# Key and value loads of an attention stage in smaller, spread pieces, and a shifted expert schedule in its last stage

### Which function is being tuned?

```python
x = x + tanh(g_xattn[0]) * matmul(fake_quant(layernorm(x)), fake_quant(ctx))
x = x + tanh(g_ffn[0]) * (layernorm(x) @ W_base.T + b_base + fourier(masked low-rank update))
# cross attention: 2 batches, 512 queries, 16 heads of 96 in 4 key/value groups,
# keys and values from the 1024 context rows and the 512 latents (1536 in all)
q, k, v = ln @ Wq.T, concat(ctx, ln) @ Wk.T, concat(ctx, ln) @ Wv.T
x = x + tanh(g_xattn[1]) * (softmax(q @ k.T / sqrt(96)) @ v) @ Wo.T
# mixture: 64 experts, top 8; flat = layernorm(x)
scores = softmax(flat @ router_weight.T + router_bias)
w = scores where among the 8 largest of a row, else 0
x = x + tanh(g_ffn[1]) * (flat * sum(w) + w @ expert_bias)
```

### Which lines change?

Keys of the next stage are loaded in nine pieces, not five: each head and packed piece is cut in three blocks of 512 columns. Six units issue them, not four. Values are loaded in three pieces in units 11, 13 and 14, not in one in unit 13. In the last stage the tables of the expert tiles shift by a unit or two, and the 32-row matmuls of a unit are made in that unit alone.

```diff
-        KV_LOAD = {0: 0, 1: 1, 2: 2, 7: 3, 13: 4}
+        K_LOAD = {0: (0,), 1: (1,), 2: (2,), 4: (3, 6), 6: (4, 7), 7: (5, 8)}
+        V_LOAD = {11: 0, 13: 1, 14: 2}
         LAST = NU - UPS
-        STATS4 = {-2: 0, 0: 1, 3: 2, 7: 3, 11: 4, 15: 5}
-        NORM4 = {-1: 0, 1: 1, 4: 2, 8: 3, 12: 4}
-        LOW4 = {0: 0, 2: 1, 5: 2, 9: 3, 13: 4}
-        ROUTE = {2: 0, 4: 1, 7: 2, 11: 3, 15: 4}
-        CHOOSE = {3: 0, 5: 1, 8: 2, 12: 3}
-        CHOOSE_REST = {4: 0, 6: 1, 9: 2, 13: 3}
-        TURN_W = {5: 0, 8: 1, 10: 2, 14: 3}
-        SCALE_X = {5: 0, 8: 1, 10: 2, 14: 3}
+        STATS4 = {-3: 0, -1: 1, 3: 2, 6: 3, 11: 4, 15: 5}
+        NORM4 = {-2: 0, 0: 1, 4: 2, 7: 3, 12: 4}
+        LOW4 = {-1: 0, 1: 1, 5: 2, 8: 3, 13: 4}
+        ROUTE = {2: 0, 5: 1, 8: 2, 11: 3, 15: 4}
+        CHOOSE = {3: 0, 6: 1, 9: 2, 12: 3}
+        CHOOSE_REST = {4: 0, 7: 1, 10: 2, 13: 3}
+        TURN_W = {6: 0, 9: 1, 12: 2, 14: 3}
+        SCALE_X = {6: 0, 9: 1, 12: 2, 14: 3}
         MIX = {7: (0, 0), 8: (0, 1), 9: (1, 0), 12: (1, 1), 13: (2, 0)}
...
         def issue_keys(engine, t, piece):
             g, b = t // B, t % B
-            if piece == 0:
-                src = k_dram[b, :, g * HD:(g + 1) * HD, :].rearrange("h d s -> d h s")
-                engine.dma_start(k_head[0:HD, b, :, :], src).then_inc(k_ld[b], 16)
-            elif piece == 1:
-                src = k_dram[b, HI, g * HD:g * HD + 2 * HP, :].rearrange("(n d) s -> d n s", n=2)
-                engine.dma_start(k_head[HD:P, b, :, :], src).then_inc(k_ld[b], 16)
+            r, cut = piece % 3, slice(piece % 3 * 512, (piece % 3 + 1) * 512)
+            if piece < 3:
+                src = k_dram[b, :, g * HD:(g + 1) * HD, cut].rearrange("h d s -> d h s")
+                engine.dma_start(k_head[0:HD, b, :, cut], src).then_inc(k_ld[b], 16)
+            elif piece < 6:
+                src = k_dram[b, HI, g * HD:g * HD + 2 * HP, cut].rearrange("(n d) s -> d n s", n=2)
+                engine.dma_start(k_head[HD:P, b, :, cut], src).then_inc(k_ld[b], 16)
...
-        def issue_values(engine, t):
+        def issue_values(engine, t, third):
             g, b = t // B, t % B
-            src = v_dram[b, g, :, :, :].rearrange("p s w -> p (s w)")
-            engine.dma_start(v_head[:, b, :, :].rearrange("p s w -> p (s w)"), src).then_inc(v_ld[b], 16)
+            part = slice(third * NS // 3, (third + 1) * NS // 3)
+            src = v_dram[b, g, :, part, :].rearrange("p s w -> p (s w)")
+            engine.dma_start(v_head[:, b, part, :].rearrange("p s w -> p (s w)"), src).then_inc(v_ld[b], 16)
...
-                rest_behind = m < 2 or m % 2 == 0
+                pairs = 2 <= m < LAST
+                rest_behind = m % 2 == 0 or not pairs
...
                 if rest_behind:
                     ins = score_rest(m, False)
-                    if m >= 2:
+                    if pairs:
```

More of the change, by code:

```diff
@@ L334, in issue_keys @@
             g, b = t // B, t % B
-            if piece == 0:
-                src = k_dram[b, :, g * HD:(g + 1) * HD, :].rearrange("h d s -> d h s")
-                engine.dma_start(k_head[0:HD, b, :, :], src).then_inc(k_ld[b], 16)
-            elif piece == 1:
-                src = k_dram[b, HI, g * HD:g * HD + 2 * HP, :].rearrange("(n d) s -> d n s", n=2)
-                engine.dma_start(k_head[HD:P, b, :, :], src).then_inc(k_ld[b], 16)
-            else:
-                r = piece - 2
-                src = k_dram[b, HI, g * HD + 2 * HP:(g + 1) * HD, r * 512:(r + 1) * 512]
+            r, cut = piece % 3, slice(piece % 3 * 512, (piece % 3 + 1) * 512)
[5 more added lines that the diff above has]
+                engine.dma_start(k_head[HD:P, b, :, cut], src).then_inc(k_ld[b], 16)
+            else:
+                src = k_dram[b, HI, g * HD + 2 * HP:(g + 1) * HD, cut]
                 engine.dma_start(k_rest[HP * r:HP * (r + 1), b, :], src).then_inc(k_ld[b], 16)
-        def issue_values(engine, t):
+        def issue_values(engine, t, third):
             g, b = t // B, t % B
-            src = v_dram[b, g, :, :, :].rearrange("p s w -> p (s w)")
-            engine.dma_start(v_head[:, b, :, :].rearrange("p s w -> p (s w)"), src).then_inc(v_ld[b], 16)
+            part = slice(third * NS // 3, (third + 1) * NS // 3)
+            src = v_dram[b, g, :, part, :].rearrange("p s w -> p (s w)")
+            engine.dma_start(v_head[:, b, part, :].rearrange("p s w -> p (s w)"), src).then_inc(v_ld[b], 16)
         block = ctx.enter_context(nc.Block())
@@ L465, in _ @@
             sp.dma_start(bias_rows, bb_d).then_inc(bb_ld, 16)
-            def load_k(t, piece):
-                issue_keys(sp, t, piece)
             def turn(n, i):
@@ L486, in _ @@
                 sp.wait_ge(turned[s], landed(12 + s))
-            for piece in range(2 + NSB):
-                load_k(0, piece)
+            for piece in range(9):
+                issue_keys(sp, 0, piece)
             store_k(1)
@@ L493, in _ @@
             sp.wait_ge(v4_st, 16)
-            issue_values(sp, 0)
+            for third in range(3):
+                issue_values(sp, 0, third)
             ring(0, stage[:, 0, 0:NC * NE], rw_d, w_split, W_WQ0 + 1)
@@ L819, in scores @@
                 if u == 0:
-                    pe.wait_ge(k_ld[b], 5 * use(t, B))
-                rest_behind = m < 2 or m % 2 == 0
+                    pe.wait_ge(k_ld[b], 9 * use(t, B))
+                pairs = 2 <= m < LAST
+                rest_behind = m % 2 == 0 or not pairs
                 if m < G:
@@ L848, in weigh @@
                 if u == 0:
-                    pe.wait_ge(v_ld[b], use(t, B))
+                    pe.wait_ge(v_ld[b], 3 * use(t, B))
                 if m > 0:
@@ L1332, in _ @@
                     wq_hi(CY_G + 1 + t, WQ_SPLIT[u])
-                piece = KV_LOAD.get(u)
-                if piece is not None and t < TS - 1:
-                    if piece < 4:
+                for piece in K_LOAD.get(u, ()):
+                    if t < TS - 1:
                         act.wait_ge(sc_ready, max(UPS * t, 1))
@@ L1338, in _ @@
                             act.wait_ge(k4_st, 64)
[L1339 to L1345, removed]
+                        issue_keys(act, t + 1, piece)
+                if u in V_LOAD and t < TS - 1:
+                    act.wait_ge(pv_ok, max(UPS * t, 1))
+                    if t == 0:
+                        act.wait_ge(v4_st, 48)
+                    issue_values(act, t + 1, V_LOAD[u])
                 if t % 2 == 0 and u in WQ_LOAD and t < TS - 2:
```

### Where does the old version spend its time?

One profiled execution on the slowest core, in us unless ns is written; L12 is line 12 of the kernel. 1 busy time (PEld: TensorE's weight loads), 2 busy tenths in 40 slices (PEclk: granted clock), 3 DMA queues, 4 the chain that ended last, 5 costly groups with the idle time before them and its releaser, 6 DMA issues.

```text
span 1046.7 us, 18642 instructions
## 1 busy us (share of the span) xinstructions
PE 999.7 (96%) x7262; PEld 552.8 (53%) x7262; DVE 643.9 (62%) x1109; ACT 652.1 (62%) x739; POOL 645.0 (62%) x348
## 2 busy tenths in 40 slices
PE   8999999999999999999899999999999999978887
PEld 4555444444554555555555555555555565545543
DVE  6989948754215555655566555665655665657657
ACT  5786535432123778767578766678866677676754
POOL 4477778433000588766678866668866667678661
PEclk9999999999999999999999999999999999999999
DMA  9986664752322999999999999999999999999995
GB/s 337 254 308 213 195 220 131 171 101 43 85 61 86 201 234 216 218 216 178 201 187 203 226 214 186 197 203 208 206 236 199 186 195 189 173 201 176 181 175 158
DMA packets 521179, 198.04 MB, mean 189 GB/s; under 512 B 485876, under 2 KB 503988, under 8 KB 521092
## 3 DMA queue, kind: packets, MB, share of 16 engines
q1 hardware_dynamic: 508932, 175.52, 83.8%
q10 hardware_dynamic: 12160, 21.34, 7.2%
HBM read 59.24 MB, written 13.63 MB: 70 GB/s over the span
## 4 chain that ended last, share of the span: by engine, by line
PE 74%; DMA 9%; SPq 4%; DVE 4%; POOL 4%; ACT 2%; issue 2%; DVEq 0%; POOLq 0%; ACTq 0%
PE ps L575 34%; PE ps L832 11%; PE ps L791 10%; PE ps L855 9%; DMA region_o<-region_y 6%; PE ps L857 5%; SPq L542 2%; PE ps L811 2%; POOL region_y L1826 1%; SPq L548 1%; DVE p_max L1661 1%; PE ps L597 1%; ACT p L1310 1%; DMA ln_t<-stage 1%; POOL x_res L1826 1%
## 5 line engine op out<-in xcount | busy, mean ns | idle before, releaser
L1826 POOL TENSOR_TENSOR region_y<-p,region_b 128x1536 f16<-128x1536 f32 x128 | 397.1, 3103 | 256.3 <-ACT region_b L1029 227.1
L1310 ACT ACTIVATE p<-ps,p_max 128x1536 f32<-128x1536 f32 x128 | 196.9, 1538 | 134.2 <-DVE p_max L1661 134.0
L1661 DVE TENSOR_REDUCE p_max<-ps 128x1 f32<-128x1536 f32 x128 | 224.7, 1755 | 72.6 <-PE ps L811 41.5
L855 PE MATMUL ps<-region_q,region_c 128*128 128x192 f16 x1536 | 207.7, 246 | 13.5 <-DMA region_o<-region_y 9.0
L1029 ACT ACTIVATE region_b<-p 128x1536 f16<-128x1536 f32 x128 | 189.7, 1482 | 49.2 <-DMA region_c<-region_b 41.1
L857 PE MATMUL ps<-region_q,region_o 128*128 128x96 f16 x1536 | 202.3, 206 | 0.0
L832 PE MATMUL ps<-region_q,region_c 128*128 128x512 f16 x768 | 186.6, 379 | 3.8 <-DMA region_q<-region_q 2.7
L855 PEld LDWEIGHTS ps<-region_q,region_c 128*128 128x128 f16 x1536 | 150.2, 98 | 38.3 <-issue 20.2
L857 PEld LDWEIGHTS ps<-region_q,region_o 128*128 128x128 f16 x1536 | 150.3, 98 | 10.9
L575 PE MATMUL ps<-region_w,region_q 128*128 128x512 f16 x576 | 137.3, 384 | 3.0 <-issue 1.9
L791 PE MATMUL ps<-ln_t,region_w 128*128 128x512 f16 x576 | 131.5, 379 | 0.0
(11 more groups left out here) (163 smaller groups left out, 1208.9 us busy)
## 6 DMA issues: line engine op xcount, KB each, us to landing
stage<-ctx_in SPq DMA_DIRECT2D x16, 512.0 KB, 4.9
stage<-ctx_t_in SPq DMA_DIRECT2D x15, 512.0 KB, 8.7
stage<-wo_in ACTq DMA_DIRECT2D x16, 384.0 KB, 4.3
k_scratch<-region_o SPq DMA_DIRECT2D x12, 384.0 KB, 6.7
stage<-wq_in ACTq DMA_DIRECT2D x12, 384.0 KB, 3.9
x_res<-x_in SPq DMA_DIRECT2D x8, 512.0 KB, 8.8
stage<-ft_in SPq DMA_DIRECT2D x8, 512.0 KB, 5.1
stage<-wb_in SPq DMA_DIRECT2D x8, 512.0 KB, 5.3
```

The source lines that it names most:

```text
L855: nc.tensor.matmul(bank(6, VW), pt_hi[:, m % PT, i, :], v_head[:, b, i, :], start=i == 0, stop=False, skip_group_check=True)
L1310: nc.scalar.activation(p32[:, m % 2, :], rows, ACT.Exp, bias=p_max[:, m % 4:m % 4 + 1], accum_out=den[:, m % 4:m % 4 + 1]).then_inc(e32_ok, 1)
L1661: nc.vector.reduce_max(p_max[:, m % 4:m % 4 + 1], rows, axis=AX, negate=True).then_inc(max_ok, 1)
L1826: return nc.gpsimd.tensor_tensor(out, a, b, op)
```

### How long did it take before?

| what | value |
|---|---|
| time, median of 3 | 1047.84 us (1047.26 to 1051.36) |
| profiled execution: time / span | 1048.55 us / 1046.7 us |
| TensorE busy | 999.7 us, 96% |
| ScalarE, VectorE, GpSimd busy | 652.1, 643.9, 645.0 us, 62% each |
| granted TensorE clock, mean | 0.996 |
| DMA | 198.04 MB, 521179 packets, mean 189 GB/s |
| chain that ended last | TensorE 74%, DMA 9% |

### What happened to the run time?

The edit saved 1.3% of the run time.

The changed kernel takes 1034.04 us (median of 4, 1032.14 to 1038.07) against 1047.55 us for the kernel before in the same comparison: ratio 0.9867, 95% interval 0.9837 to 0.9898. That is 13.9 us by the ratio, more than twice the 6 us that was forecast. The profiled execution took 1035.88 us, its span is 1034.1 us.

What follows compares the result with a forecast made beforehand. TensorE was taken to set the pace in the eight attention stages, copies close behind, losing time in short waits. 4 + 3.4 + 1.5 - 3, about 6 us less than 1047.84, gave 1042 us, range 1036 to 1048.5.

Steps and rivals of the forecast that it cites:

- the term for the loads: Attention stages: with key and value loads in thirds, about half of TensorE's 9.0 us low-transpose waits go, 4 us gained.
- put the delay down to the key load: Weight transposes of 6.73 and 8.54 us, the latter read as crossing a stage border where the key load begins.
- the router's wait for its transposed tile: Last stage: of 6.1 us in three waits, the 3.4 us one goes; tile 4 keeps most of the 2.7 us.
- 1.5 us for the 32-row matmuls: Last stage: unpaired, their 4.0 us wait for the exponent falls away; counted 1.5 us, as ScalarE and VectorE are close behind.
- the mix right behind its turned weights: Unit 9: a mix directly following its turned weights, one of the costs counted together at 3 us.
- The 3 us set against the gain: Costs together: more 32-row/full matmul changes, unit 9's mix, six more ScalarE issues per stage, smaller packets; 3 us, no row.
- the forecast's rival of 1054 us: Seven stages: added ScalarE issues cost 8 us, transposes queue behind one another so no transpose wait goes; slower given 0.10.

### Why was the prediction wrong?

The direction was right, and so was the place, waits behind DMA transposes. The forecast was 1042 us with 1036 us as the lowest likely time; measured were 1034.04 us. The step that failed is the term for the loads: it was put at 4 us, half of the 9.0 us that TensorE waited for the low transpose of the weights. The loads brought about twice that. Of the 13.9 us in all, 4.9 us come with the last stage alone, which leaves 9.0 us, and in the profiled executions stages 1 to 6 became 9.9 us shorter (499.4 to 489.5 us).

The main cause is the pair of undivided loads of 576 KB around each stage border, values in unit 13 and keys in unit 0 of the next stage, some 17 us apart (405.5 and 422.6 us at the first border before). The weight transposes beside them land late (one took 8.54 us, and 4.5 us after the change), and TensorE waits, since the weights have little lead there: from the landing to the matmul that reads them 0.4 us on average for unit 15, against 3.9 us for unit 6. Four profiled kernels issue each of the two loads within one unit, and their stages 1 to 6 took 496.1 to 501.0 us; four spread one load or both over several units, and theirs took 489.5 to 493.3 us. These are single executions, and two of them with the same code in these stages differ by 3.3 us.

For the values the spread is what counts. With the value load alone issued as three pieces in units 11, 13 and 14 the kernel took 1040.95 us against 1048.34 us, a ratio of 0.9902 (0.9870 to 0.9935): 10.3 us by that ratio, 7.4 us by the two medians. With the same three pieces all in unit 13 the ratio was 1.0019, so the smaller pieces alone do nothing. A whole value load in another unit was not run.

The forecast put the delay down to the key load, since an 8.54 us transpose stood at the border where that load begins. That place holds. Worked out from the starts of the units in the two traces, 6.4 of the 9.9 us lie in units 2 and 3 of the six stages (71.0 to 64.6 us together): unit 2 uses the weights of unit 15, whose transposes run beside the key load, and unit 3 follows it. Another 2.2 us lie in unit 15 (31.0 to 28.8 us), which uses the weights of unit 12, transposed beside the value load. With the keys alone in nine spread pieces the kernel took 1044.78 us against 1048.34 us, ratio 0.9948, 5.5 us (3.6 us by the medians); in the execution that was profiled, one of its fastest at 1041.06 us, stages 1 to 6 took 489.7 us, as little as with the whole change.

But beside spread values the spread keys add nothing that the times show: with the key pieces put back into their old units the changed kernel's ratio was 0.9856 (0.9827 to 0.9884), against 0.9867 (0.9837 to 0.9898) for the full change. Values alone and last stage alone multiply to 0.9902 x 0.9953 = 0.9855, which is all of it; keys alone and last stage alone multiply to 0.9948 x 0.9953 = 0.9901. So the gains of keys and values overlap: spreading either takes away most of the loss. Which of the two counts for more stays open. By the times it is the values, but the intervals touch (0.9870 to 0.9935 and 0.9921 to 0.9975); by the profiled stages it is the keys (489.7 against 492.7 us), but 3.0 us is no more than two executions of the same code differ by. How the value load reaches the transpose of unit 15, whose lead was 0.4 us before and 1.0 us with the values spread alone, is argued and not shown: in the kernel before, the transposes of units 13 and 14 between the two took 4.3 and 4.6 us (means of stages 1 to 5), within the 3.9 to 5.3 us of units 0 to 11. Keys cut but not spread, with values as before, were not run.

Why the waits gave 4 us on paper: the forecast halved one row of one list. In stages 1 to 6 that row itself fell from 7.0 to 3.0 us, just the 4 us of the forecast. But TensorE waited there 10.8 us under four names before, and 3.0 us under one after, so 3.8 us more went under other names, and the rest of the 9.9 us stands under no listed wait: in unit 2 of stage 2 a wait listed at 1.68 us lengthened the unit by 1.84 us, and the next unit then waited 0.74 us. The row for the whole span, 9.0 us before and 8.2 us after, hides all this, since other waits of the same name remain or are new in the first and the last stage.

The last stage was forecast at 3.4 us for the router's wait for its transposed tile and 1.5 us for the 32-row matmuls. Alone it gave 1044.00 us against 1048.71 us, ratio 0.9953, 4.9 us (2.9 to 6.9 us by its interval), so the size was about right; that it came out to the very sum is luck, since costs are in the measured number that the forecast kept apart. The router's wait fell from 6.1 to 2.5 us and the wait of the 32-row matmuls for the exponent from 5.2 us to nothing, once they were no longer made for two units at once, both as forecast; what either brought by itself was not measured. And a cost that was forecast is there: the mix right behind its turned weights waits 2.4 us for ScalarE. A turn of weights waits another 2.5 us, which was not forecast.

The 3 us set against the gain for this mix, more issues, smaller packets and changes of matmul shape were an estimate with no row. The wait of the mix is there, inside the last stage's 4.9 us; of the others nothing showed. The kernel with the cut values alone, at once in unit 13, had a ratio of 1.0019 with an interval that reaches to no difference, and with the keys alone in nine pieces, four more issues per stage, the kernel became faster. The ground of the forecast's rival of 1054 us, that the transposes queue behind one another and not behind the loads, is refuted by the run that moved the undivided key loads into units 7 to 10: in stage 1 the transpose of unit 6 then took 8.9 us and that of unit 15 4.7 us, and the time stayed, 1050.21 us, ratio 1.0005.

### What carries over to other kernels?

When DMA engines are busy, as here, with latency-bound work, such as transposes that feed the next matmul, a large prefetch beside them is paid in the lead of that work: spread it over several iterations, and leave enough of them before the next burst for the lead to grow back. In this kernel moving the whole key loads to a calmer place only moved the jam, and cutting the value load without moving its pieces did nothing. To price such a change, take the waits of the affected stages under all names (10.8 us here), and the length of the stages against the best of them (499.4 us against six times 82.0 us, 7.4 us), rather than half of one row for the whole span; 9.9 us were gained. And when two bursts meet, try each alone and both: here the gains did not add.

### What did the runs show of the hardware?

Low transposes of 128 x 1536 two-byte elements took 3.7 us from issue to landing in units 10 and 11 of stage 5, where no load ran beside them, and 6.3 to 9.0 us in unit 15 of stages 1 to 5, beside 576 KB in the other queue (kernel before). The Trainium skill, page "DMA: Bandwidth & Descriptors", section "Rules for kernel authors", advises to coalesce many small transfers into one large one. Here one transfer of 576 KB and three of 192 KB at the same moment made no difference that is clear (1.0019, interval 0.9998 to 1.0041), and three of 192 KB in different units were better by 1% (0.9902). The page gives overhead as the reason, for transfers under 64 KB; these pieces are larger, and what they changed is how late the transposes beside them land.

One larger wait turned out to cost little. ScalarE's wait for the high transpose, ahead of its copy of the exponents, was 41.1 us before; with the keys alone it was 17.8 us and with the values alone still 32.8 us, in profiled executions of nearly the same time, 1041.06 and 1041.14 us.
